# Norms of the later tokens inside the near-attention loop, and a tokenizer written out in full

## Time and profile before

| what | value |
|---|---|
| median of 3 runs | 1839.26 us (1838.7 to 1840.63) |
| the profiled execution's own time, and its span | 1837.87 us, 1836.1 us |
| TensorE / VectorE / ScalarE / GpSimd busy | 82% / 68% / 60% / 39% |
| tokenizer | 47 to 268 us; TensorE busy 184.5 of the 210 us from 47 to 257, VectorE 134.4, ScalarE 132.8 |
| edge DMAs of GpSimd | first 46.8 us, last starts at 249.6 us |
| 64 units of the near loop | about 352 to 517 us |
| in 420 to 510 us | TensorE busy 83.7, VectorE 62.1, ScalarE 60.7, GpSimd 0 us |
| in 530 to 616 us | TensorE busy 3.0, VectorE 80.8, ScalarE 17.3, GpSimd 33.5 us |
| one copy of transposed probabilities | 0.68 us on VectorE, 0.60 us on ScalarE |
| two exponentials of a unit together | 1.27 us on ScalarE |

### The profile page before, as it was taken

How to read it: one execution, slowest core, us unless ns; L and a number is a source line. 1 busy time by engine, 2 the same in 40 slices (tenths; PEclk the granted TensorE clock), 3 DMA queues, 4 the chain that set the end, 5 groups by cost and what they waited for, 6 DMA issues and landing times. The chain is left out here.

```text
span 1836.1 us, 24673 instructions
## 1 busy us (share of the span) xinstructions
PE 1499.7 (82%) x7976; PEld 662.5 (36%) x7976; DVE 1254.0 (68%) x2397; ACT 1093.2 (60%) x1911; POOL 708.3 (39%) x753
## 2 busy tenths in 40 slices
PE   1888871899930399999999968998989989699998
PEld 0566651555510133333333333323333233333333
DVE  3666675777769657777777645665666666578876
ACT  1665636676731257777777733554655555487875
POOL 3666731330004456565565600211121121255655
PEclk9999995999975599999999978999999999799999
DMA  9444011000000275555555300000000000256565
GB/s 231 91 75 75 1 46 47 1 1 1 1 2 0 49 162 133 124 134 122 130 127 139 94 1 1 1 1 1 1 1 0 1 1 1 47 118 139 114 146 116
DMA packets 92173, 113.53 MB, mean 62 GB/s; under 512 B 42808, under 2 KB 48656, under 8 KB 90768
## 3 DMA queue, kind: packets, MB, share of 16 engines
q1 hardware_dynamic: 84664, 107.14, 26.6%
q10 hardware_dynamic: 3288, 4.80, 0.8%
q0 software_dynamic: 4096, 0.07, 0.2%
HBM read 92.92 MB, written 8.78 MB: 55 GB/s over the span
## 5 line engine op out<-in xcount | busy, mean ns | idle before, releaser
L1306 POOL TENSOR_TENSOR f_total<-f_total,f_term 128x512 f32<-128x512 f32 (+1 forms) x286 | 360.2, 1259 | 290.9 <-DVE f_term L1278 276.3
L1131 ACT ACTIVATE f_hid<-bank,bias 128x1024 f32<-128x1024 f32 (+1 forms) x312 | 326.0, 1075 | 88.3 <-PE bank L980 86.3
L980 PE MATMUL bank<-f_XT,f_w 64*128 64x512 f32 (+1 forms) x1248 | 313.4, 613 | 14.1 <-ACT f_hid L1131 14.0
L2243 DVE TENSOR_REDUCE a_nm<-bank 128x1 f32<-128x1024 f32 (+5 forms) x204 | 206.2, 1023 | 137.5 <-PE bank L2069 76.2
L2156 ACT ACTIVATE a_prb<-bank,a_nm 128x1024 f32<-128x1024 f32 (+5 forms) x204 | 194.5, 955 | 168.0 <-DVE a_nm L2243 167.1
L992 PE MATMUL bank<-f_hid,f_w 128*64 128x512 f32 (+1 forms) x1248 | 292.8, 590 | 0.2 <-DVE f_term L1278 0.2
L1278 DVE SCALAR_TENSOR_TENSOR f_term<-bank,bias,f_wb 128x512 f32<-128x512 f32 (+1 forms) x286 | 206.0, 725 | 110.6 <-PE bank L992 96.8
L2069 PE MATMUL bank<-a_QT,a_KT 64*128 64x512 f32 (+4 forms) x848 | 211.6, 572 | 41.2 <-ACT a_prb L2156 39.1
L2007 POOL TENSOR_SCALAR a_vs<-Y,a_fc,a_tot 128x64 f32<-128x64 f32 x192 | 72.6, 393 | 322.8 <-DVE a_tot L2209 316.6
L2091 PE MATMUL bank<-a_prb,a_vs 128*64 128x512 f32 (+4 forms) x848 | 181.4, 534 | 0.9 <-POOL a_vs L2007 0.9
L524 POOL DMA_INDIRECT edge_cells_dram<-edge_one,edge_cell x128 | 142.5, 1113 | 62.0 <-issue 35.1
(11 more groups left out here) (280 smaller groups left out, 2240.3 us busy)
## 6 DMA issues: line engine op xcount, KB each, us to landing
f_wb<-f_gates_dram SPq DMA_DIRECT2D x156, 512.0 KB, 6.5
edge_cells_dram<-blank ACTq DMA_DIRECT2D x4, 1024.0 KB, 10.3
edge_cells<-edge_cells_dram SPq DMA_DIRECT2D x4, 1024.0 KB, 9.2
img_row<-img_col SPq DMA_DIRECT2D x4, 841.0 KB, 12.1
img_col<-img_col SPq DMA_DIRECT2D x4, 840.8 KB, 8.3
img_row<-img_col SPq DMA_DIRECT2D x4, 826.5 KB, 15.6
img_col<-in_x_dram SPq DMA_DIRECT2D x4, 784.0 KB, 8.3
out_dram<-H SPq DMA_DIRECT2D x9, 256.0 KB, 10.1
```

Source lines behind the costliest of these rows:

```text
L980: mm = e.matmul(hidden_bank[n % 2][:, h, 0:w], w1[h * D:(h + 1) * D, x, :], XT[h * D:(h + 1) * D, s * BANK:s * BANK + w], start=True, stop ...
L1131: e.activation(hid[n % HR][:, :, 0:w], hidden_bank[n % 2][:, :, 0:w], func, bias=bcol(name + "_b1", x)).then_inc(S["act_done"], 1)
L1306: e.tensor_tensor(total[s % 2][:, 0:w], total[s % 2][:, 0:w], term[k % TR][:, 0:w], ALU.add).then_inc(S["summed"], 1)
L2243: e.tensor_reduce(nm[t % RT][:, s:s + 1], src, axes, ALU.max, negate=True).then_inc(Z["max_ready"], 1)
```

```diff
         def tok_tensor(e):
...
-                        e.matmul(b[:, 0:CT], W("tok_w2", g), h1_hi[c % 2][:, :], start=True, stop=False)
-                        e.matmul(b[:, 0:CT], W("tok_w2", g), h1_lo[c % 2][:, :], start=False, stop=True).then_inc(t_logit, 1)
...
+            def gate_logits(c):
+                e.wait_ge(t_relu, c + 1)
+                for g in range(G5):
+                    k = SLOT["gate", c * G5 + g]
+                    slot_free(k)
+                    for h in range(2):
+                        mm = e.matmul(tok_slot(k)[:, h, 0:HALF], tok_w2[h * D:(h + 1) * D, g, :],
+                                      h1[c % 2][h * D:(h + 1) * D, :], start=True, stop=True)
+                    mm.then_inc(t_logit, 1)
...
+            for c in range(NC):
+                if c + 1 < NC:
+                    first_product(c + 1)
+                gate_logits(c)
+                if c >= TLAG:
+                    turn(c - TLAG)
+                if c >= 1:
+                    last_product(c - 1)
...
         def tok_scalar(e):
+                e.activation(h1[c % 2][:, :], bank[0][:, 0:HALF], ACT.Relu, bias=bcol("tok_b1")).then_inc(t_relu, 1)
...
+        SPLIT = 7
+        STATS_AT = {(0, 0): 4, (0, 1): 11, (0, 2): 18, (0, 3): 25, (1, 0): 32, (1, 1): 39, (1, 2): 46, (1, 3): 53}
+        ROUNDS = [(k, b) for k in range(2) for b in range(0, B, 2)]
+        SMALL_AT = [STATS_AT[k, b + 1] + SPLIT - 1 for k, b in ROUNDS]
...
+        def norm_moments(ch, e, st, m):
+            ch.mark(e.tensor_tensor(m[:, 0, :], st[:, :, 1], st[:, :, 4], ALU.add))
+            ch.mark(e.tensor_tensor(m[:, 1, :], st[:, :, 1], st[:, :, 4], ALU.subtract))
+            ch.link(e.tensor_tensor(m[:, 2, :], st[:, :, 2], st[:, :, 5], ALU.add))
+            ch.link(e.scalar_tensor_tensor(out=m[:, 1, :], in0=m[:, 1, :], scalar=D / 4.0, in1=m[:, 1, :],
+                                           op0=ALU.mult, op1=ALU.mult))
+            ch.link(e.tensor_tensor(m[:, 2, :], m[:, 2, :], m[:, 1, :], ALU.add))
+            e.tensor_scalar(m[:, 3, :], m[:, 2, :], 1.0 / D, LN_EPS, ALU.mult, ALU.add).then_inc(ln_var, 1)
+        def norm_factors(ch, e, m, r):
+            e.wait_ge(ln_std, r + 1)
+            ch.link(e.reciprocal(m[:, 3, :], m[:, 3, :]))
+            e.scalar_tensor_tensor(out=m[:, 4, :], in0=m[:, 0, :], scalar=-0.5, in1=m[:, 3, :],
+                                   op0=ALU.mult, op1=ALU.mult).then_inc(ln_scaled, 1)
+        def deviations(e, m, r):
+            e.wait_ge(ln_var, r + 1)
+            e.activation(m[:, 3, :], m[:, 3, :], ACT.Sqrt).then_inc(ln_std, 1)
...
         def near_gpsimd(e):
+            for r, (k, first) in enumerate(ROUNDS):
+                e.wait_ge(ln_scaled, r + 1)
+                for b in (first, first + 1):
+                    y, h = far_rows(Y, b), far_rows(H, b)
+                    ch.link(e.tensor_tensor(y, y if k == 0 else h, far_over_d(r, 3, b - first), ALU.mult))
+                    shifted = e.tensor_tensor(y, y, far_over_d(r, 4, b - first), ALU.add)
+                    if k == 0:
+                        ch.link(shifted)
+                        ch.link(e.tensor_tensor(y, y, gb[:, 0, :].unsqueeze(1).broadcast_to([P, FAR_T, D]), ALU.mult))
+                        e.tensor_tensor(h, h, y, ALU.add).then_inc(ln_added, 1)
...
         def near_vector(e):     # end of each unit u
+                        for t in range(i, i + n):
+                            last = e.bn_stats(st[:, b % 2 * FAR_T + t, :], rows[:, t, :])
...
+            y, h = near_rows(Y), near_rows(H)      # behind the loop
+            for k in range(2):
...
+                ch.link(e.tensor_tensor(y, (y, h)[k], near_over_d(k, 3), ALU.mult))
+                ch.link(e.tensor_tensor(y, y, near_over_d(k, 4), ALU.add))
+                if k == 0:
+                    ch.link(e.tensor_tensor(y, y, gb[:, 0, :].unsqueeze(1).unsqueeze(1).broadcast_to([P, B, NEAR_T, D]), ALU.mult))
+                    ch.link(e.tensor_tensor(h, h, y, ALU.add))
...
-            near_or_far(e, near_vector, far_vector)
-            stage_end(e, 4)
-            norm_vector(e, 0, Y, 0)
-            stage_end(e, 5)
-            norm_vector(e, 1, H, None)
-            stage_end(e, 6)
+            near_or_far(e, near_vector, far_vector, lambda: norm_vector(e, 0, Y, 0), lambda: norm_vector(e, 1, H, None))
```

More of the change, by code:

```diff
@@ L89, in build @@
     cols, at = {}, 0
-    for name, n in (("tok_w2", G5 * P), ("a0_q", P), ("a0_k", P), ("a0_v", P), ("a0_o", P)):
+    for name, n in (("a0_q", P), ("a0_k", P), ("a0_v", P), ("a0_o", P)):
         cols[name] = at
@@ L475, in build @@
         tokT = [sb(f"tokT{b}", [P, NPAD], F32, ctx_t) for b in range(2)]
-        h1 = [sb(f"h1_{b}", [P, CT], F32, ctx_t) for b in range(2)]
-        h1_hi = [sb(f"h1_hi{b}", [P, CT], F32R, ctx_t) for b in range(2)]
-        h1_lo = [sb(f"h1_lo{b}", [P, CT], F32R, ctx_t) for b in range(2)]
+        h1 = [sb(f"h1_{b}", [P, HALF], F32, ctx_t) for b in range(2)]
         NG = 3
+        GB = 3
+        NC = B * CPB
+        TLAG = 4
         gate = [sb(f"gate{b}", [P, CT], F32, ctx_t) for b in range(NG)]
@@ L528, in tok_gpsimd @@
                 e.wait_ge(cells_set[w], E_PER // WAYS * 16)
-        def tok_tensor(e):
[L531 to L558, removed]
-                        e.matmul(b[:, 0:CT], W("tok_w2", g), h1_hi[c % 2][:, :], start=True, stop=False)
-                        e.matmul(b[:, 0:CT], W("tok_w2", g), h1_lo[c % 2][:, :], start=False, stop=True).then_inc(t_logit, 1)
[L562 to L592, removed]
@@ L594, in tok_scalar @@
-        def tok_scalar(e):
[L595 to L616, removed]
@@ L618, in tok_vector @@
-        def tok_vector(e):
-            e.sem_inc(t_stored, 2)
-            e.sem_inc(t_inH, 2)
-            e.wait_ge(tok_zeroed, UB)
[L622 to L647, removed]
-                    if c + 1 < UC:
-                        split(c + 1)
-                    e.wait_ge(t_out, i * UC + max(c - 1, 0) + START)
-                    for g in range(G5):
-                        e.wait_ge(t_gate, i * (UC * G5) + (c * G5 + g + 1 + 4))
-                        e.tensor_tensor(gated[c % 2][:, g, :].rearrange("p (h w) -> p h w", w=IW),
-                                        gate[(c * G5 + g) % NG][:, :].rearrange("p (h w) -> p h w", w=IW),
-                                        taps(g, u, j), ALU.mult).then_inc(t_gated, 1)
-                    if c >= 1:
-                        store(c - 1)
-                store(UC - 1)
-                for u in range(UB):
-                    for k in range(0, TPB, TPC):
-                        r = u * TGROUPS + k // TPC
-                        e.wait_ge(t_turned, i * (UB * TGROUPS) + (r + 1 + START))
-                        whole = k + TPC < TPB
-                        n, hi = (TPC, P) if whole else (1, IMG % P)
-                        e.tensor_copy(H[0:hi, bass.ds(i * (UB * TPB) + (u * TPB + k), n), :],
-                                      bank[2 + r % 2][0:hi, :].rearrange("p (t c) -> p t c", c=P)[:, 0:n, 0:D]
-                                      ).then_inc(t_inH, 1)
@@ new lines, in tok_slot, with slot_free, first_product, last_product @@
+        def tok_slot(k):
+            return psum[:, 2 + 2 * (k % GB):4 + 2 * (k % GB), :]
+        SLOTS_OF = []
+        for c in range(NC):
+            SLOTS_OF += [("gate", c * G5 + g) for g in range(G5)]
+            if c >= TLAG:
+                SLOTS_OF.append(("turn", c - TLAG))
+        SLOTS_OF += [("turn", r) for r in range(NC - TLAG, NC)]
+        SLOT = {job: k for k, job in enumerate(SLOTS_OF)}
+        def tok_tensor(e):
+            def slot_free(k):
+                if k >= GB:
+                    kind, n = SLOTS_OF[k - GB]
+                    e.wait_ge(t_gate if kind == "gate" else t_inH, n + 1)
+            def first_product(c):
+                b, j = divmod(c, CPB)
+                if j == 0:
+                    e.wait_ge(img_copied[b % UB], (b // UB + 1) * 48)
+                if c >= 1:
+                    e.wait_ge(t_relu, c)
+                for g in range(G5):
+                    for h in range(2):
+                        mm = e.matmul(bank[0][h * D:(h + 1) * D, 0:HALF], tok_w1[:, g, :],
+                                      taps(g, b % UB, j, h * ROWS // 2, (h + 1) * ROWS // 2),
+                                      start=(g == 0), stop=(g == G5 - 1))
+                mm.then_inc(t_h, 1)
+            def gate_logits(c):
+                e.wait_ge(t_relu, c + 1)
+                for g in range(G5):
+                    k = SLOT["gate", c * G5 + g]
+                    slot_free(k)
+                    for h in range(2):
+                        mm = e.matmul(tok_slot(k)[:, h, 0:HALF], tok_w2[h * D:(h + 1) * D, g, :],
+                                      h1[c % 2][h * D:(h + 1) * D, :], start=True, stop=True)
+                    mm.then_inc(t_logit, 1)
+            def last_product(c):
+                e.wait_ge(t_gated, (c + 1) * G5)
```

(171 more changed lines are left out.)

65 lines of the change are left out of this document (26 added, 39 removed).

## The result

| what | before | after |
|---|---|---|
| median | 1839.95 us | 1784.74 us |
| ratio, 95% interval | | 0.9702, 0.9685 to 0.9719 |
| profiled execution's own time, span | 1837.87, 1836.1 us | 1783.71, 1781.9 us |

A forecast was written before the change was run, and what follows sets the result against it. The prediction took VectorE to set the time in the tail, with TensorE idle for 83 us, and to fill the loop's units. It summed 61 + 13 - 29 = 45 us less: 1794 us, range 1772 to 1812 us.

The forecast's parts named there:

- The tail would shrink by 61 us, to 22: Between near loop and experts: statistics 4.2 us, six passes about 10, small steps and table load about 4, meeting 3.
- The loop would grow by 29 us: Near loop: statistics add 16 us, small steps on VectorE about 5, square roots with table loads about 8.
- my 13: Four rounds inside the near loop: small steps on VectorE about 5 us, four square roots with table loads about 8.
- three statistics show, but for a quarter, in full: 16 us: Near loop: VectorE's unit of about 1.85 us is full; statistics add 0.4 us in each of 56 units, a quarter hidden.
- The tokenizer would give 13 us: Tokenizer: block of transposes and refill behind each loop turn go, 13 us less; earlier gates offset by transposes, 0.6 us a chunk.
- GpSimd's edge DMAs would end a few us before the stage: Tokenizer's end: GpSimd's edge DMAs finish only a few us before the shortened stage does.
- The way to the other side: VectorE's 24 small two-operand steps each held by a GpSimd pass of about 3.5 us: 84 us, about 1878 us; slower 0.03.
- The three terms: Tail 61 us less, tokenizer 13 us less, near loop 29 us more.

## Why the prediction was right about the gain, and too small by 10 us

The main cause of the measured 55 us is that two whole norms, which had 83.1 us to themselves while TensorE stood idle, now run inside the near loop, whose engines had room for most of them; the tail shrank to 18.8 us and the loop grew by 25.4 us. That it is the overlap and not the cheaper form was shown by moving the same new steps behind the loop: that tail took 88.7 us, and the kernel 1825.2 us instead of 1784.7. The other part is the tokenizer: put alone into the kernel before, it made it 20 us faster by the medians (1821.3 against 1841.4 us) and 17.2 us by the traces.

1. *The tail would shrink by 61 us, to 22.* Right, 64.3 us, to 18.8. Nearly all of the error is one term: I took a pass over 1024 elements as 1.7 us, so six as 10 us, and they took 1.22 us each, 7.3 us. The rate was a mean of three passes over 1600 elements in the old norms, 2.66 us each, and hid that they differ: two took 1.81 and 1.82 us, and the first 4.49 us, beside a GpSimd pass of 4.44 us. Alone, VectorE needs 1.1 to 1.2 ns an element, not the 1.66 of the mean. The small steps took 3.9 us, about the 4 that I had for them and one table load; the load itself lay in the loop.

2. *The loop would grow by 29 us: 16 for the statistics, 5 for small steps, 8 for square roots and their table loads.* It grew by 25.4. With the statistics left out the rounds alone cost 13.6 us, against my 13, but the 13 is right in part by luck. The small steps did take 5.0 us (1.25 us in each of four units). For the table loads I had written 8 us, where eight of 1.28 us alone are 10.2; taking them away gave back 5.2 us of the loop (7.4 us of the kernel), as the loads of the first round (382.2 to 385.0 us) lay in part beside attend products, which started at 383.8 and kept TensorE busy for 3.6 us. That leaves some 3 us of the rounds that I had not named, no more than the scatter of single executions. The term that was too large is that of the statistics, the next point. The Trainium skill, "ScalarE: Activation LUTs", section "What ACT_TABLE_LOAD costs", gives about 2.66 us for a switch, of which 1.28 us is the load and the rest a drain. The load is 1.28 us here too, but two switches with the square root between them held the exponentials for only 2.85 us in all, so no such drain shows in this trace.

3. *A unit (one of the 64 turns of the near loop) is filled by VectorE, so three statistics show, but for a quarter, in full: 16 us.* The step that failed is what fills the unit. In the kernel before, units that follow each other directly took 1.84 us and were filled by TensorE; VectorE could have done one in 1.73. With 0.39 us of statistics VectorE does fill them: they took 2.11 us, 0.27 more, with no gap left on VectorE. Around the attend products the statistics lie in VectorE's waits, and the longest step from one maximum to the next even became shorter (5.04 instead of 5.41 us). Over the 16 units of an image this is 0.20 us a unit, half of what three statistics take, so 11 us in 56 units by this estimate. Leaving the statistics out gave back 11.8 us of the loop and 12.1 us of the kernel. The trace of the kernel without the rounds has 15.0 us for them, but that execution took 5.6 us more than the median of its four, and in two of its units the clock had fallen, which cost 2.5 us.

4. *The tokenizer would give 13 us.* This is the term that missed by most: it gave 17.2 us, and its own work became 23.0 us shorter (last copy into `H` at 244.8 us instead of 267.8). From the rows of both traces: 28 chunks (448 pixels each) at 7.02 instead of 7.18 us are 4.5 us; the work behind the last product shrank from 10.1 us (257.7 to 267.8) to 2.3 (242.5 to 244.8), 7.8 us; the remainder, some 11 us, is the block of transposes between the two turns of the old loop with its refill, where the row of products starts only at 156.4 us after the last product ended at 146.4. I had priced both blocks and the refill together at 13 us and given the chunk nothing. For the chunk that was nearly right: the gate logits with their waits became 0.7 us shorter (3.25 to 2.56), and the transposes took 0.56 us of it.

5. *GpSimd's edge DMAs would end a few us before the stage.* Wrong in direction: the last one starts at 247.1 us, 2.3 us behind the last copy, and the next stage waits until 250.9. These DMAs run as long as before (there the last one starts at 249.6 us); it is the tokenizer that became shorter than I had forecast. With a quarter of these DMAs left out the kernel took 1778.9 us, 5.9 us less. That took away 6 us of the tokenizer's 23.

6. *The way to the other side: VectorE's small steps held by GpSimd's passes.* The mechanism is real, and was seen in another kernel than the one predicted: with the norms behind the loop steps of 0.20 us took 3.03 us, to the end of a GpSimd pass. In the kernel after it does not bite, since the steps of a round come when GpSimd has finished the round before: each of the four times the step that was held for 3.03 us took 0.20. A pass took 2.44 or 3.05 us, not the 3.5 that I had taken. By the Trainium skill, "SBUF — State Buffer", section "SBUF: two separate sides", a VectorE instruction with two SBUF inputs and a GpSimd instruction that reads SBUF take a shared pair of ports as an exclusive lock for a whole instruction. The 3.03 us agree with it.

Left out of the prediction was the clock of TensorE, which is below full in parts of the new loop (mean 0.94, before 0.98). It fell with the table loads taken away (0.95), with the statistics taken away (0.96) and with the rounds taken away (0.96) as well, so none of them alone causes it. What it costs as a whole was not isolated; it is contained in the 25.4 us. Without the rounds two spells of low clock cost 1.4 and 1.1 us, and the same loop took 199.0 us at a mean clock of 0.94 in one trace and 202.5 us at 0.92 in another.

The three terms missed by 3.3, 3.6 and 4.2 us, all to the same side; less the 2 us that the untouched rest took more, 45 us became 54 in the trace.

## What to carry to other kernels

Work that stands alone between two stages can be worth far more inside a neighbouring loop, and its price there is read from the spacing of the units and not from an engine's busy time: here a portion of 0.39 us cost 0.27 in units where VectorE had 0.11 us to spare, and 0.20 on average. Steps shared between VectorE and GpSimd have to be staggered, or a step of 0.2 us becomes one of 3. When a stage is shortened, look first for the engine that ends it next: here GpSimd's DMAs, off the path before, kept 6 of 23 us. And take a rate from single instructions beside which no other engine was working on the same memory, not from the mean of a row.

## What the runs showed of the hardware

- The granted clock of TensorE fell to the lower of its two levels (1.2 instead of 2.4 GHz) in the middle of the new loop, in stretches of some us, although TensorE never rested for more than 2.6 us there. Around the third round after, where it stood for an exponential for 2.57 us (until 470.6) and 2.03 us (until 475.9):

```profile
470.00:475.00 5.00, 3.19 (x16) 1.93 (x16) 4.69 (x13) 4.94 (x7) 1.01 (x1) 0.75 0.00 0
475.00:480.00 5.00, 4.15 (x16) 2.54 (x17) 2.90 (x8) 3.94 (x8) 4.92 (x3) 0.57 0.00 0
480.00:485.00 5.00, 4.99 (x38) 3.33 (x38) 5.00 (x15) 3.91 (x8) 3.79 (x2) 1.00 0.00 0
```

  TensorE makes 16 matmuls in each of the first two stretches and 38 in the third. In the old loop the clock stayed full from 372 to 527 us. With the rounds left out the clock fell all the same, to a mean of 0.52 from 398.5 to 402.0 us and 0.59 from 490.0 to 494.2 us, although TensorE never waited for more than 1.5 us between 345 us and the end of that loop; a wait of 1.47 us stood about 1 us ahead of both spells. The same wait at 444.1 and 450.1 us was followed by no fall, so what decides it stays open.
- One statistic (`bn_stats` over 64 elements) took 0.13 us in a row of 16 or more (2.12 us for 16), and three of them put VectorE's next instruction off by 0.39 us (371.18 to 371.57).
- The float32 gate logits, two products of 64 rows each, took 2.56 us a chunk with their waits; the split products they replaced took 3.25 us (113.28 to 116.53 us in the trace before) with theirs, a wait of 0.75 us among them.
- One pass of VectorE over 1600 float32 elements (two inputs) took 1.81 us while GpSimd rested and 4.49 us beside a GpSimd pass of 4.44 us; a step on 42 elements took 0.20 and 3.03 us.
